# Routed experts: weights stationary and rows moving in the gate and up products of larger experts

## The diff under test

For classes 2 and 3, a gate or up product takes a 128x128 block of the weights as the stationary operand, and all 192 or 320 rows move. The result lies with hidden columns on partitions, as the down product needs it, so the hidden rows are not turned; VectorE writes its product straight into the operand of the down product. Eight blocks of hidden columns follow each other, gate and up alternating, then all down products, with the first 64 rows last. Class 1 keeps its products and the turn of its hidden rows. In all classes, the second and third block of the next expert's rows are turned within the expert, no longer ahead of it and behind it. The bank that held the turned hidden rows becomes a second one for the down product.

```diff
--- before.py
+++ after.py
@@ -1792,7 +1792,7 @@
 
     BIG = 64
     CLASSES = (1, 2, 3)
-    UNITS, BLOCKS, FILLS = 5, 3, 3
+    UNITS, BLOCKS, FILLS = HIDDEN // P, 3, 3
     PAIRS = EXPERTS // 2
     HALF = HIDDEN // 2
     MC = HALF // P
@@ -1808,13 +1808,12 @@
 
         X = [sb(f"x{p}", [P, BLOCKS, D]) for p in range(2)]
         xT = [sb(f"xT{p}", [P, DC, CAP]) for p in range(2)]
-        silu, H = ([sb(f"{n}{i}", [P, HALF]) for i in range(2)] for n in ("silu", "h"))
-        hT = [sb(f"hT{i}", [P, MC, P]) for i in range(2)]
+        silu = [sb(f"silu{i}", [P, BANK]) for i in range(2)]
+        H, hT = sb("h", [P, HALF]), sb("hT", [P, UNITS, CAP])
         Y = [sb(f"y{p}", [P, BLOCKS, D]) for p in range(2)]
         fold = sb("fold", [BIG, D])
         ident = sb("ident", [P, P])
-        psG, psU, psX = ([ctx.enter_context(nc.psum_tensor(f"g_ps{n}{i}", [P, BANK], F32)) for i in range(2)] for n in "GUX")
-        psT, psD = (ctx.enter_context(nc.psum_tensor(f"g_ps{n}", [P, BANK], F32)) for n in "TD")
+        psG, psU, psX, psD = ([ctx.enter_context(nc.psum_tensor(f"g_ps{n}{i}", [P, BANK], F32)) for i in range(2)] for n in "GUXD")
         consts_in, y_cleared = sem("consts_in"), sem("y_cleared")
         x_in, g_in, u_in, d_in, y_stored = ([sem(f"{n}{p}") for p in range(2)] for n in ("x_in", "g_in", "u_in", "d_in", "y_stored"))
         x_full, x_taken = sem("x_full"), sem("x_taken")
@@ -1825,17 +1824,13 @@
 
         FIRST = {0: (2, BIG, 0), 1: (0, P, BIG), 2: (1, P, BIG + P)}
 
-        def units(c):
-
-            return 1 if c < 2 else 2 * c - 1
+        def rows(c):
+
+            return BIG + (c - 1) * P
 
         def fills(c):
 
             return 1 if c < 2 else c
-
-        def more(i, n, of):
-
-            return 1 if i < n - 1 else 1 + of - n
 
         def count(eng, e):
 
@@ -1895,208 +1890,155 @@
 
             @block.tensor
             def _(pe):
-                def turn_rows(e, it, p, first, last):
...
+                def turn_rows(e, it, p, j):
+
+                    k, r, _ = FIRST[j]
+                    pe.wait_ge(x_in[p], 32 * it + 32)
+                    pe.wait_ge(x_taken, FILLS * e + j + 1)
+                    if r < P:
+                        pe.sem_inc(carried, 1)
+                    for c in range(DC):
+                        mm = pe.transpose(psX[(p + j) % 2][:, c * r:(c + 1) * r], X[p][0:r, k, c * P:(c + 1) * P], ident[0:r, 0:r])
+                    mm.then_inc(x_full, 1)
+
+                def two_groups(ps, rows_of, weights, chunks):
+
+                    for i in range(chunks):
+                        for hf in range(2):
+                            mm = pe.matmul(ps[hf * BIG:(hf + 1) * BIG, :], rows_of(i, hf), weights(i, hf),
+                                           start=(i == 0), stop=(i == chunks - 1), tile_position=(0, hf * BIG))
+                    return mm
+
+                def few_rows(e, it, p):
+
+                    for W, ps, full in ((WG, psG, g_full), (WU, psU, u_full)):
+                        if W is WU:
+                            pe.wait_ge(u_in[p], 16 * it + 16)
+                        two_groups(ps[0], lambda d, hf: xT[p][:, d, 0:BIG],
+                                   lambda d, hf: W[p][:, d, hf * HALF:(hf + 1) * HALF], DC).then_inc(full, UNITS)
+                    turn_rows(e + 1, it + p, 1 - p, 1)
+                    pe.wait_ge(h_ready, UNITS * e + UNITS + 2)
+                    for i in range(MC):
+                        mm = pe.transpose(psU[1][:, i * P:(i + 1) * P], H[:, i * P:(i + 1) * P], ident[:])
+                    mm.then_inc(t_full, 1)
+                    turn_rows(e + 1, it + p, 1 - p, 2)
+                    pe.wait_ge(hT_ready, e + 1)
+                    pe.wait_ge(y_ready, BLOCKS * e + 1)
+                    pe.wait_ge(d_in[p], 16 * it + 16)
+                    two_groups(psD[0], lambda i, hf: hT[:, i, hf * BIG:(hf + 1) * BIG],
+                               lambda i, hf: WD[p][:, hf * MC + i, :], MC).then_inc(d_full, BLOCKS)
+
+                def many_rows(e, it, p, c):
+
+                    for m in range(UNITS):
+                        cols = slice(m * P, (m + 1) * P)
+                        for W, ps, full in ((WG, psG, g_full), (WU, psU, u_full)):
+                            if W is WG:
+                                pe.wait_ge(h_ready, UNITS * e + m + 1)
+                            elif m == 0:
+                                pe.wait_ge(u_in[p], 16 * it + 16)
+                            for d in range(DC):
+                                mm = pe.matmul(ps[m % 2][:, 0:rows(c)], W[p][:, d, cols], xT[p][:, d, 0:rows(c)],
+                                               start=(d == 0), stop=(d == DC - 1))
+                            mm.then_inc(full, 1)
+                        if m == UNITS - 2:
+                            turn_rows(e + 1, it + p, 1 - p, 1)
+                    turn_rows(e + 1, it + p, 1 - p, 2)
+                    pe.sem_inc(t_full, 1)
+                    pe.wait_ge(y_ready, BLOCKS * e + 1)
+                    pe.wait_ge(d_in[p], 16 * it + 16)
+                    for b in range(1, c):
+                        at = BIG + (b - 1) * P
+                        for m in range(UNITS):
+                            if b == 1:
+                                pe.wait_ge(h_ready, UNITS * e + m + 3)
+                            mm = pe.matmul(psD[b % 2][:], hT[:, m, at:at + P], WD[p][:, m, :], start=(m == 0), stop=(m == UNITS - 1))
+                        mm.then_inc(d_full, 1)
+                    if c == 3:
+                        pe.wait_ge(y_ready, BLOCKS * e + 2)
+                    two_groups(psD[c % 2], lambda i, hf: hT[:, hf * MC + i, 0:BIG],
+                               lambda i, hf: WD[p][:, hf * MC + i, :], MC).then_inc(d_full, 1 + BLOCKS - c)
 
                 def expert(e, it, p, c):
-
...
 
                     pe.wait_ge(x_taken, FILLS * e + FILLS + 2)
                     pe.wait_ge(g_in[p], 16 * it + 16)
-                    pe.wait_ge(h_ready, UNITS * e + 1)
-                    first_two_halves(WG, psG, g_full)
-                    pe.wait_ge(u_in[p], 16 * it + 16)
-                    first_two_halves(WU, psU, u_full)
                     if c == 1:
-                        turn_hidden(0)
...
+                        few_rows(e, it, p)
+                    else:
+                        many_rows(e, it, p, c)
 
                 pe.wait_ge(consts_in, 16)
-                turn_rows(0, 0, 0, 0, FILLS)
+                for j in range(FILLS):
+                    turn_rows(0, 0, 0, j)
                 with pe.Fori(0, PAIRS) as it:
                     sizes = [count(pe, it * 2 + i) for i in range(2)]
                     for p in range(2):
                         e = it * 2 + p
-                        turn_rows(e + 1, it + p, 1 - p, 0, 2)
+                        turn_rows(e + 1, it + p, 1 - p, 0)
                         branches(pe, sizes[p], lambda c: expert(e, it, p, c))
-                        turn_rows(e + 1, it + p, 1 - p, 2, FILLS)
 
             @block.scalar
             def _(act):
-                def take_rows(e, p, first, last):
...
+                def take_rows(e, p, j):
+
+                    _, r, at = FIRST[j]
+                    act.wait_ge(x_full, FILLS * e + j + 1)
+                    act.copy(xT[p][:, :, at:at + r], psX[(p + j) % 2][:, 0:DC * r].rearrange("p (c r) -> p c r", c=DC)
+                             ).then_inc(x_taken, 1)
 
                 def expert(e, p, c):
 
-                    n = units(c)
...
+                    if c == 1:
+                        act.wait_ge(g_full, UNITS * e + UNITS)
+                        act.activation(silu[0][:], psG[0][:], ACT.Silu).then_inc(silu_ready, UNITS)
+                        take_rows(e + 1, 1 - p, 1)
+                        act.wait_ge(t_full, e + 1)
+                        act.copy(hT[:, 0:MC, 0:P], psU[1][:].rearrange("p (c r) -> p c r", c=MC)).then_inc(hT_ready, 1)
+                        take_rows(e + 1, 1 - p, 2)
+                    else:
+                        for m in range(UNITS):
+                            act.wait_ge(g_full, UNITS * e + m + 1)
+                            act.activation(silu[m % 2][:, 0:rows(c)], psG[m % 2][:, 0:rows(c)], ACT.Silu).then_inc(silu_ready, 1)
+                            if m == UNITS - 2:
+                                take_rows(e + 1, 1 - p, 1)
+                        take_rows(e + 1, 1 - p, 2)
+                        act.sem_inc(hT_ready, 1)
+                    act.wait_ge(d_full, BLOCKS * e + BLOCKS)
+                    act.copy(fold[:], psD[0 if c == 1 else c % 2][BIG:2 * BIG, :]).then_inc(half_out, 1)
 
                 act.sem_inc(x_taken, 2)
-                act.sem_inc(hT_ready, 1)
-                take_rows(0, 0, 0, FILLS)
+                for j in range(FILLS):
+                    take_rows(0, 0, j)
                 with act.Fori(0, PAIRS) as it:
                     sizes = [count(act, it * 2 + i) for i in range(2)]
```

(80 more changed lines are left out.)

## What the kernel has to compute

```python
D, E, K, H = 512, 32, 4, 1024
capacity = max(1, int(N / E * K * CAP_FACTOR))        # 320
buf = jnp.zeros((E + 1, capacity, d), xf.dtype).at[e_s, p_s].set(xf[tok])[:E]
h = jax.nn.silu(jnp.einsum('ecd,edh->ech', buf, wg)) * jnp.einsum('ecd,edh->ech', buf, wu)
out_e = jnp.einsum('ech,ehd->ecd', h, wd)
gathered = out_e[flat_e, jnp.minimum(pos, capacity - 1)]
contrib = gathered * (flat_g * keep.astype(xf.dtype))[:, None]
routed = jnp.zeros_like(xf).at[tok].add(contrib)
```

## Where the time went without the edit

| what | before |
| --- | --- |
| time, median of three runs | 3956.78 us |
| profiled execution | 3956.85 us, span 3955.0 us |
| granted clock of TensorE, mean | 0.932 |
| TensorE busy | 3480.3 us, 88% |
| weight loads of TensorE | 1596.9 us, 40% |
| VectorE busy | 1274.3 us, 32% |
| ScalarE busy | 999.1 us, 25% |
| GpSimd busy | 421.9 us, 11% |
| DMA | 509.54 MB, mean 129 GB/s |
| 2700 to 3860 us of the span: TensorE busy | 1075.64 of 1160 us |

### Its profile

The page is one execution under the profiler, slowest core; times in us unless marked ns, Lnnn a source line. Parts: engine busy times, 40 slices in busy tenths (PEclk is TensorE's granted clock), DMA queues, the critical chain, the costliest instruction groups (busy, mean ns, idle before and its releaser), DMA issues. The chain is left out here.

```text
span 3955.0 us, 47658 instructions
## 1 busy us (share of the span) xinstructions
PE 3480.3 (88%) x16448; PEld 1596.9 (40%) x16449; DVE 1274.3 (32%) x2245; ACT 999.1 (25%) x2002; POOL 421.9 (11%) x433
## 2 busy tenths in 40 slices
PE   6993999799989997999999799996899989989980
PEld 3452777544444442222222254443344434333430
DVE  4544666304040306767677230000000000000104
ACT  2221555312020202555555211110111111111110
POOL 1100111202020100000000013430000000000006
PEclk8996889799999997999999889998999999999995
DMA  4229777502020104223230501105745483677437
GB/s 142 109 99 215 167 163 165 186 6 80 5 74 11 48 11 128 75 78 110 75 112 33 194 0 58 52 23 196 271 175 209 154 308 134 251 264 267 161 114 231
DMA packets 261690, 509.54 MB, mean 129 GB/s; under 512 B 66312, under 2 KB 79416, under 8 KB 261533
## 3 DMA queue, kind: packets, MB, share of 16 engines
q1 hardware_dynamic: 248252, 477.29, 37.2%
q0 software_dynamic: 10240, 26.67, 2.1%
q10 hardware_dynamic: 3040, 3.44, 0.3%
HBM read 390.13 MB, written 127.12 MB: 131 GB/s over the span
## 5 line engine op out<-in xcount | busy, mean ns | idle before, releaser
L945 DVE TENSOR_REDUCE d_raw<-d_psM 128x1 f32<-128x512 f32 x512 | 331.5, 679 | 94.9 <-PE d_psM L744 93.5
L859 ACT ACTIVATE d_p<-d_psS 128x512 f32<-128x512 f32 x512 | 288.9, 597 | 239.6 <-PE d_psS L766 237.0
L2078 DVE TENSOR_TENSOR g_h<-g_silu,g_psU 128x512 f32<-128x512 f32 x92 | 63.2, 687 | 749.9 <-PE g_psU L1919 439.4
L784 PE MATMUL d_psO<-d_p,d_v 128*32 128x512 f32 x1024 | 270.6, 604 | 6.2 <-issue 5.5
L784 PE MATMUL d_psO<-d_p,d_ones 128*32 128x512 f32 x1024 | 269.5, 605 | 0.0
L1366 PE MATMUL c_psM<-c_xnT,c_w 128*128 128x512 f32 x512 | 223.1, 598 | 3.7 <-ACT c_xnT L1200 3.7
L744 PE MATMUL d_psM<-d_kA,d_qA 128*128 128x512 bf16 x512 | 202.4, 396 | 22.1 <-DMA d_v<-v 14.8
L1375 PE MATMUL c_psA<-c_w,c_hT 128*128 128x512 f32 x512 | 220.4, 592 | 0.0
L1919 PE MATMUL g_psG<-g_wg,g_xT 128*128 128x512 f32 x480 | 219.3, 600 | 0.0
L1968 PE MATMUL g_psD<-g_wd,g_hT 128*128 128x512 f32 x480 | 217.4, 595 | 0.0
L1919 PE MATMUL g_psU<-g_wu,g_xT 128*128 128x512 f32 x480 | 215.9, 593 | 0.0
(11 more groups left out here) (251 smaller groups left out, 5351.5 us busy)
## 6 DMA issues: line engine op xcount, KB each, us to landing
g_wg<-L_ffn_wg SPq DMA_DIRECT2D x32, 2048.0 KB, 12.2
g_wu<-L_ffn_wu SPq DMA_DIRECT2D x32, 2048.0 KB, 11.1
g_wd<-L_ffn_wd SPq DMA_DIRECT2D x32, 2048.0 KB, 9.7
xbuf<-d_zeros SPq DMA_DIRECT2D x16, 1280.0 KB, 6.3
g_x<-xbuf SPq DMA_DIRECT2D x33, 512.0 KB, 10.2
out_e<-g_y SPq DMA_DIRECT2D x32, 512.0 KB, 9.9
b_kA<-k SPq DMA_DIRECT2D x64, 220.5 KB
k<-a_pieces SPq DMA_DIRECT2D x8, 1323.0 KB, 4.8
```

Source lines behind the costliest of these rows:

```text
L784: mm = pe.matmul(psO[at * HD:(at + 1) * HD, 0:nq], w, probs[a][buf][0:G.key_rows, j * nq:(j + 1) * nq], start=(f == 0 and j == 0), stop=(l ...
L859: act.activation(probs[a][buf][0:G.key_rows, 0:n], psS[a][buf][0:G.key_rows, 0:n], ACT.Exp).then_inc(exp_done[a], 1)
L945: dve.tensor_reduce(raw[a][:, f:f + 1], psM[i % 2][:], AX.X, ALU.max).then_inc(max_taken, 1)
```

## On the chip

Change in run time: +6.9%.

The changed kernel takes 4229.72 us, the median of four runs (4225.85 to 4233.09), against 3955.29 us before: slower, at a ratio of 1.0695 (95% interval 1.0682 to 1.0707), or 274 us. The forecast was 3914 us.

The account below looks back on a forecast made before the run. TensorE was taken to bound the expert stage. Turns saved (34 us), waits filled (15 us, perhaps half returned in part) and earlier weights (unsized), less 5 to 10 us for loads, were put at about -43 us: 3,914 us, range 3,890 to 3,942.

Parts of the forecast that it names:

- 64 of 192 columns for 24 of 512: Gate and up of a 192-row expert: 24 products of 512 columns become 64 of 192, the same total of columns.
- 78 were forecast: Turns of hidden rows in larger experts: 78 of 92 go, at 0.44 us each, saving 34 us.
- 15 were forecast: Next rows' turns inside the expert fill hidden-row waits and end hand-over stalls: 15 us, perhaps half returned in row-load-bound stretches.
- weights that come free earlier: Gate and up weights come free a little earlier, which may take some of the 43.1 us away; no size given.
- 5 to 10 us for loads: Allowance for 128-column weight loads, 190 ns against a 0.16 us pass, in six or so 192-row experts.
- the 43.1 us of waits for rows: TensorE's waits in the expert stage for the next rows from DRAM, called most of that stage's waiting.
- The strongest way to the other side: Loads hidden only under long passes: 50 ns shown on 128 passes in 18 larger experts, 115 us added; slower overall 0.08.

## Afterwards

### Why the prediction was wrong

**The main cause.** The kernel became 274 us slower because TensorE's code for the loop over the experts grew from 1,344 to 1,664 weight loads and passes and no longer stays on the engine, so it is fetched again by DMA in the 16 rounds of the loop. TensorE waits for it about 10 us per expert: its waits put down to "issue", for no engine and no data that the profile shows, went from 9.7 to 321.6 us, and the packets of the instruction queue from 104 to 240. The kernel before, with nothing added but one compare and branch per expert and 40 products behind it that never run (again 1,664 weight loads and passes), took 4285.12 us with the same 240 packets; with 20 such products (1,504) it took 3958.9 us with 104. The changed kernel with the path of class 2 left out (its four experts on the longer path of class 3) had 5.0 us of such waits and 102 packets.

**The step that failed.** The prediction put the code at nothing, without a reason. It saw that inside an expert the groups follow each other without a gap, and summed only products, turns, weight loads and waits for data. The groups do follow each other within an expert's straight code, but not at the jumps between the paths. The number of products, 64 of 192 columns for 24 of 512, was in the prediction as a count of columns; it was never counted as code that six paths in one loop must hold. That missing term measured 312 us.

**What the size of the loop means.** The page "Runtime: NRT & Kernel Launch" of the Trainium skill, section "Instruction fetch mechanics", puts TensorE's instruction memory at 2,048 instructions, refilled in blocks of 256 (16 KiB), and says that a taken branch to a target outside the current window of two blocks must wait for a fetch. The trace agrees with the block (3.93 MB in 240 packets, 16.4 KB each) and with waits at jumps. It does not agree with two blocks: the loop of the kernel before, 1,344 weight loads and passes long, jumps back in every round and fetched no packet from 2810 to 3860 us. Nor does a loop stay because it is shorter than 2,048: with 1,664 weight loads and passes and about 100 further instructions it did not. Here the measurement decides.

**The loss, term by term**, from the two traces of the kernels before and after, between the first expert's rows at 2710 us and the last group of down products, which began 269.7 us later than before (4108.66 against 3838.95 us):

| term | us |
| --- | --- |
| waits for issue, 321.6 - 9.7 | +311.9 |
| waits for next rows from DRAM, 16.5 - 30.6 | -14.1 |
| waits for hidden and turned rows, 9.9 - 33.7 | -23.8 |
| TensorE busy, 1065.0 - 1070.6 | -5.6 |
| sum | +268.4 |

**What went as forecast.** 308 of 368 transposes of hidden rows went, 77 turns of 0.44 us, or 34 us; 78 were forecast. A class 1 expert waits 0.30 us for its hidden rows instead of 0.89, since a turn of the next rows stands in between; in the timeline of the changed kernel:

```profile
4106.38 0.66 PE L1901 MATMUL g_psX<-g_ident,g_x 128*128 128x128 f32 x4
4107.33 0.66 PE L1922 MATMUL g_psU<-g_ident,g_h 128*128 128x128 f32 x4 [0.30 <-DVE g_h L2027]
```

**A sum that came close by other terms.** The forecast sum, -43 us, has no fetches in it. With the path of class 2 left out of both, where the loop fetches no code any more, the changed kernel took 3993.73 us and the kernel before 4034.97 us, 41.2 us more. That the two agree is in part luck. In this pair 85 turns of 0.44 us go, 37 us. The waits for hidden and turned rows fell from 32.5 to 9.2 us, by 23 us, where 15 were forecast with about half of it lost again to the row loads. The waits for rows from DRAM, which by the forecast might fall a little with weights that come free earlier, rose behind the first expert's rows from 13.1 to 39.1 us, by 26. About 7 us more came from the rest of TensorE's busy time, and no run shows from which part. In the kernel with all three paths the waits for rows fell instead, perhaps because TensorE already stood still for its code while the rows came; that was not tried. A changed kernel with all three paths and less code was not run either, so that the change would gain some 40 us there is an inference.

**The sum itself** does not follow from its own terms: 34 us of turns and half of 15 us, less 5 to 10 us for loads, make 31 to 37 us. It takes all of the 15 us (39 to 44) or an unsized gain from earlier weights to reach 43. And the 43.1 us of waits for rows, which it called most of the waiting, hold 12.5 us that lie before 2700 us; in the stage behind they are 30.6 of 74.0 us, the largest part but less than half.

**The strongest way to the other side was another one.** As the likeliest way to a slower kernel the prediction named weight loads, 190 ns each, that show under short passes, with the kernel at 4,025 us. Eight passes of 192 columns, each with a load of its own, start every 1.30 us, 162.5 ns a pass, where 512 columns at 3.43 us for eight give 161 ns. No load showed, and the 5 to 10 us allowed for it were not needed. The time came out on that side, and beyond it, for another reason.

**Why TensorE's busy time fell by 5.6 us and not 34.** The granted clock fell in the waits. Busy time and granted clock of TensorE in three stretches of the changed kernel, ahead of a wait, over it and behind it:

```profile
3130.00:3141.00 11.00, 11.00 (x39) 4.54 (x37) 1.05 (x2) 0.59 (x1) 0.00 (x0) 1.00 0.97 375
3141.00:3165.00 24.00, 5.78 (x16) 3.72 (x15) 0.68 (x1) 1.18 (x3) 0.00 (x0) 0.57 0.47 149
3165.00:3197.00 32.00, 32.00 (x123) 22.65 (x122) 3.41 (x7) 3.86 (x9) 0.00 (x0) 1.00 0.02 2
```

The clock column (the third from the end) is 1.00, 0.57 and 1.00: of the two levels of 1.2 and 2.4 GHz, mostly the lower one while TensorE waited, and at the first gate group behind it, which took 4.42 us instead of 2.15. In all of the stage, the gate groups, which stand first, took 21.3 us more than the up groups for 320 columns (264.3 against 243.0) and 19.0 us more for class 1 (76.2 against 57.2); without the waits, in the changed kernel with the path of class 2 left out, it was 12.9 and 5.1 us. In the kernel before the gate groups took 13.1 us more than the up groups (219.3 against 215.9 and 125.5 against 115.8), so by these rows some 27 us of the 34 went there.

### What to carry to other kernels

Before a change that splits products finer inside a loop, count the instructions of the whole loop body on that engine, over all its branches, also those seldom taken, and not only the columns that move; in this kernel no cost showed at 1,504 weight loads and passes, and some 330 us at 1,664. Idle time put down to "issue" at the start of branches, together with more packets on the instruction queue, is the mark of it. Code that never runs, added to the kernel before, shows it by itself, and leaving out a path shows what the change is worth without it.

### What the runs showed of the hardware that was not expected

- The limit is sharp: 160 weight loads and passes more in a loop body of 1,504 cost 326 us (4285.12 - 3958.9), none of them ever run.
- A wait for code is longer than the transfer of its blocks. The 133 packets from 2810 to 4130 us take 0.8% of the time of 16 DMA engines, by estimate 169 us in all and 1.3 us each, and the waits for issue in that stretch add up to 301 us. The longest hold several blocks, fetched in steps: 5 packets start in the wait of 18.8 us from 3029 to 3048 us, 4 in that of 13.64 us from 3141 to 3155 us. With one packet in the wait, TensorE stood 4.0 us where the DMA engines moved nothing else (2863 to 2867 us) and 8.9 us where they were busy all the time (3607 to 3616 us). Another wait with one packet and engines as busy was of 3.1 us (3295 to 3298 us). So code may wait behind the transfers of weights and rows, but no run took the two apart.
- Passes of 192 float32 columns with a new 128x128 weight block each run at the pace of their columns, though one load is recorded with 190 to 204 ns and the pass holds TensorE for 162.5 ns.
